# Expert layer: tokens finished in slot order, with scattered rows that carry residual, gain, gate and token number, and the last norm added into the output by accumulating DMAs

**Profile.** The page is one execution under the profiler, slowest core; times in us unless marked ns, Lnnn a source line. Parts: engine busy times, 40 slices in busy tenths (PEclk is TensorE's granted clock), DMA queues, the critical chain, the costliest instruction groups (busy, mean ns, idle before and its releaser), DMA issues. The chain is left out here.

```text
span 1283.1 us, 21371 instructions
## 1 busy us (share of the span) xinstructions
PE 981.0 (76%) x8174; PEld 575.3 (45%) x8174; DVE 773.7 (60%) x2243; ACT 564.3 (44%) x1016; POOL 335.8 (26%) x194
## 2 busy tenths in 40 slices
PE   5885999898898997998997999648998888405500
PEld 3553644444444444444444444425666666405500
DVE  3785375777756875767676883136666655501287
ACT  2300254664445662546653557326665555101122
POOL 4511016700136502147102100102000000077273
PEclk9997999999999999999999999978999998557855
DMA  9799650285610590700774200171003000354444
GB/s 314 191 293 241 100 96 1 76 119 57 121 34 2 135 114 16 140 2 33 143 76 72 51 3 2 50 212 33 17 18 148 2 1 2 60 118 143 154 122 117
DMA packets 93397, 116.24 MB, mean 91 GB/s; under 512 B 10670, under 2 KB 70903, under 8 KB 93168
## 3 DMA queue, kind: packets, MB, share of 16 engines
q1 hardware_dynamic: 83808, 102.50, 36.2%
q10 hardware_dynamic: 6416, 6.30, 1.7%
q0 software_dynamic: 3072, 6.07, 1.6%
HBM read 81.10 MB, written 35.68 MB: 91 GB/s over the span
## 5 line engine op out<-in xcount | busy, mean ns | idle before, releaser
L865 ACT ACTIVATE pt<-st_ps 128x1024 f32<-128x1024 f32 (+3 forms) x384 | 295.9, 810 | 210.1 <-PE st_ps L655 207.7
L1006 DVE CUSTOM_DVE_ANT_0 junk<-bank_ps,tri 128x128 bf16<-128x128 f32 (+3 forms) x512 | 244.9, 488 | 87.1 <-PE bank_ps L629 63.8
L629 PE MATMUL bank_ps<-ks,qs 96*128 96x512 bf16 (+3 forms) x619 | 200.4, 331 | 76.8 <-DVE mp L1010 29.3
L1010 DVE TENSOR_REDUCE mp<-bank_ps 128x1 f32<-128x512 f32 x256 | 176.9, 691 | 76.9 <-PE bank_ps L629 62.5
L655 PE MATMUL st_ps<-qs,ks 99*128 99x512 bf16 (+3 forms) x768 | 199.4, 326 | 0.9 <-ACT pt L865 0.7
L672 PE MATMUL o_ps<-pt,vp 128*17 128x256 f32 (+3 forms) x3072 | 182.4, 328 | 0.0
L629 PEld LDWEIGHTS bank_ps<-ks,qs 96*128 96x128 bf16 x619 | 59.6, 97 | 189.1 <-DVE mp L1010 73.6
L653 PE MATMUL st_ps<-after,ident 128*128 128x128 bf16 x512 | 102.3, 220 | 5.6 <-ACT pt L865 4.8
L490 POOL TENSOR_TENSOR xn<-xn,sw 128x512 f32<-128x512 f32 x16 | 20.3, 1267 | 306.6 <-DVEq L1052 306.6
L672 PEld LDWEIGHTS o_ps<-pt,vp 128*17 128x17 f32 x3072 | 68.3, 97 | 69.8 <-issue 33.1
L655 PEld LDWEIGHTS st_ps<-qs,ks 99*128 99x128 bf16 x768 | 74.0, 98 | 39.8 <-ACT pt L865 2.6
(11 more groups left out here) (222 smaller groups left out, 1678.2 us busy)
## 6 DMA issues: line engine op xcount, KB each, us to landing
qk_scratch<-part SPq DMA_DIRECT2D x16, 768.0 KB, 3.6
qs<-qk_scratch SPq DMA_DIRECT2D x96, 128.0 KB, 9.0
ks<-qk_scratch SPq DMA_DIRECT2D x96, 128.0 KB, 9.4
xn<-in_x SPq DMA_DIRECT2D x6, 1024.0 KB, 8.8
pt<-in_w_t SPq DMA_DIRECT2D x5, 1024.0 KB, 10.9
xb<-in_x SPq DMA_DIRECT2D x4, 1024.0 KB, 11.0
x<-xn SPq DMA_DIRECT2D x4, 1024.0 KB, 5.4
b_x<-x SPq DMA_DIRECT2D x32, 128.0 KB, 2.8
```

What stands on the lines that cost most here:

```text
L629: last = nc.tensor.matmul(bank, queries, ks[g][0:SROWS, j, k0:k0 + keys], start=True, stop=True)
L865: nc.scalar.activation(pt[:, s % PT_BUFS, 2 * h:2 * h + 2, off:HALF], st_ps[:, h, :, off:HALF], ACT.Exp, scale=DH ** -0.5).then_inc(exp_do ...
L1006: ins = nc.vector.tensor_tensor_reduce(out=junk[:, turn % 2, 0:keys], in0=bank_ps[:, turn % 2, 0:keys], in1=tri[:, HALF - keys:HALF], scal ...
L1010: ins = nc.vector.tensor_reduce(mp[:, row, 1:2], bank_ps[:, turn % 2, 0:keys], AX.X, ALU.max)
```

**Timings so far.**

| | before |
|---|---|
| median of 3 runs | 1288.76 us (1286.76 to 1296.15) |
| profiled execution, its own time | 1284.93 us |
| its span in the trace | 1283.1 us |
| PE busy | 981.0 us (76%) |
| DVE busy | 773.7 us (60%) |
| ACT busy | 564.3 us (44%) |
| POOL busy | 335.8 us (26%) |
| bytes moved | 116.24 MB, mean 91 GB/s |
| indirect DMAs, scatters and gathers | 32 and 32 |

**Reference program.**

```python
def _moe(x, wg, w1, b1, w2, b2):
    ...
    gates = softmax(xf @ wg); idx = argmax(gates)
    loc = running count of the token's expert; keep = loc < cap
    slot = where(keep, idx * cap + loc, E * cap)
    disp = zeros((E * cap, D)).at[slot].set(xf, mode='drop')
    h = einsum('ecd,edf->ecf', disp, w1) + b1
    y = einsum('ecf,efd->ecd', h, w2) + b2
    return where(keep, gate_val * y[slot], 0)
...
y1 = _ln(x + _mha(x, ...), ln1_g, ln1_b)
y2 = _ln(y1 + _moe(y1, ...), ln2_g, ln2_b)
...
h = _layernorm(x) * (1 + cb) + sb
x = x + gb * _L0_ffn_ref(h, ...)      # the output
```

**Patch.** The routing now also gives every over-capacity token one of the empty slots, so that each of the 4096 slots holds exactly one token and no zeros have to be written. Scattered rows have 514 numbers instead of 256: the residual, the gain of its batch entry, the gate (0 for a token over capacity) and the token's row number in the output. Each expert's result stays in PSUM, with the bias b12 added by a one-row matmul; VectorE multiplies it by the gate and adds the residual from there, and norm and gain follow in slot order, within the expert's turn. The result is added to the output in memory by four accumulating indirect DMAs per expert. The output already holds x2 plus shift, which GpSimd adds and SyncE stores during `batch_attention`. The second table, the gathers and the last loads of x2 are gone.

```diff
@@ batch_attention @@
             def load_x2(r):
                 if r >= 2:
                     sp.wait_ge(x2_free, r - 1)
+                    sp.wait_ge(x2_shifted, r - 1)
...
+            def store_x2(r):
+                sp.wait_ge(x2_shifted, r + 1)
+                for b in range(B):
+                    sp.dma_start(out_v[r][b], x2_out[r % 2][NP * b:NP * (b + 1), :, :]).then_inc(x2_stored[r % 2], 16)
...
-            for r in range(E):
-                sp.dma_start(slots[r], zero[:]).then_inc(zero_out, 16)
-            sp.wait_ge(zero_out, 16 * E)
...
+            def shifted(r):
...
+                nc.gpsimd.tensor_tensor(x2_out[r % 2][:], x2[r % 2][:], shift[:].unsqueeze(1).to_broadcast([P, IN_ROUND, D]),
+                                        ALU.add).then_inc(x2_shifted, 1)
...
+                if 3 <= r < 7:
+                    few = slice(8 * (r - 3), 8 * (r - 2))
+                    nc.gpsimd.tensor_copy(rows[:, few, GAIN:GAIN + D], gain[:].unsqueeze(1).to_broadcast([P, 8, D]))
@@ experts, SyncE @@
+            sp.wait_ge(scattered, 16 * TILES)
+            for e in range(E):
+                if e >= BUFS:
+                    sp.wait_ge(added[e % 2], ADDED * ((e - BUFS) // 2 + 1))
+                sp.dma_start(buf[e % BUFS][:], slots_v[e]).then_inc(buf_in[e % BUFS], 16)
@@ experts, TensorE @@
+            def multiply(e):
+                pe.wait_ge(t_read, KC * (e + 1))
+                if e >= 2:
+                    pe.wait_ge(p_read, R * (e - 1))
...
+                        product = p_ps[e % 2][u][:, (t % 2) * D:(t % 2 + 1) * D]
+                        nc.tensor.matmul(product, ones[:], b12[0:1, e, :], start=True, stop=False)
                         for k in range(KC):
...
+                            last = nc.tensor.matmul(product, rows_t[e % 2][:, k, t * P:(t + 1) * P], w12[:, e, k, :],
+                                                    start=False, stop=(k == KC - 1))
@@ experts, ScalarE @@
+            def normalise(e):
+                act.wait_ge(rstd_ready, 2 * e + 2)
+                if e >= 2:
+                    act.wait_ge(added[e % 2], ADDED * (e // 2))
...
@@ experts, GpSimd @@
             for t in range(TILES):
                 nc.gpsimd.indirect_dma_start(
                     out=slots_in, out_offset=bass.IndirectOffsetOnAxis(ap=to_i[:, t:t + 1], axis=0),
-                    in_=y_all[:, t, :], in_offset=None, bounds_check=E * CAP - 1, oob_is_err=False)\
-                    .then_inc(S["scattered"], 16)
-            ...
-            gather(0)
-            gather(1)
-            ...
+                    in_=rows[:, t, :], in_offset=None, bounds_check=E * CAP - 1, oob_is_err=False)\
+                    .then_inc(scattered, 16)
+            for e in range(E):
+                pool.wait_ge(final, e + 1)
+                for t in range(R):
+                    nc.gpsimd.indirect_dma_start(
+                        out=out, out_offset=bass.IndirectOffsetOnAxis(
+                            ap=buf[e % BUFS][:, t, TOKEN:TOKEN + 1].bitcast(I32), axis=0),
+                        in_=zn[e % 2][:, t, :], in_offset=None, bounds_check=B * T - 1, oob_is_err=False,
+                        compute_op=ALU.add).then_inc(added[e % 2], 16)
@@ experts, VectorE: routing of spilled tokens (each hand_over waits for its operations) @@
+            hand_over(nc.vector.tensor_scalar(taken[:], totals, float(CAP), None, ALU.min))
+            ...
+            hand_over(nc.vector.tensor_reduce(spill[:], spills[:], AX.X, ALU.add))
...
+            hand_over(nc.vector.tensor_tensor(slot[:], slot[:], kept[:], ALU.mult))
+            hand_over(nc.vector.tensor_tensor(to_i[:], to[:], slot[:], ALU.add))
@@ experts, VectorE: one expert @@
+            def weigh(e):
+                n = e % 2
+                if e >= 2:
+                    dve.wait_ge(normal, R * (e - 1))
...
+                        nc.vector.scalar_tensor_tensor(
+                            z[n][:, t, :], p_ps[n][u][:, (t % 2) * D:(t % 2 + 1) * D], buf[e % BUFS][:, t, GATE:GATE + 1],
+                            buf[e % BUFS][:, t, 0:D], ALU.mult, ALU.add).then_inc(p_read, 1)
...
+            def scale(e):
+                n = e % 2
+                dve.wait_ge(normal, R * (e + 1))
+                nc.vector.tensor_tensor(zn[n][:], zn[n][:], buf[e % BUFS][:, :, GAIN:GAIN + D], ALU.mult).then_inc(final, 1)
+
+            weigh(0)
+            invert(0)
+            for e in range(1, E):
+                weigh(e)
+                scale(e - 1)
+                invert(e)
+            scale(E - 1)
```

More of the change, by code:

```diff
@@ L1214, in batch_attention @@
         std = sb("b_std", [P, 2, 2, IN_ROUND])
-        zero = sb("b_zero", [P, 4 * D])
+        gain, shift, tokens = sb("b_gain", [P, D]), sb("b_shift", [P, D]), sb("b_tokens", [P, TILES], I32)
+        x2_out = [sb(f"b_x2_out_{n}", [P, IN_ROUND, D]) for n in range(2)]
         g2, b2, gb, sums32 = sb("b_g2", [P, D]), sb("b_b2", [P, D]), sb("b_gb", [P, D]), sb("b_sums32", [P, 3, P])
@@ L1281, in _ @@
                 sp.dma_start(sums32[:, n, :], ins[src]).then_inc(last_c_in, 16)
[L1282 to L1286, removed]
+            sp.dma_start(hold["order"][:], ins["order"].partition_broadcast(P)).then_inc(last_c_in, 16)
+            sp.dma_start(hold["earlier"][:].rearrange("p e f -> p (e f)"), ins["earlier"].partition_broadcast(P))\
+              .then_inc(last_c_in, 16)
+            sp.dma_start(tokens[:], ins["token"]).then_inc(last_c_in, 16)
+            def store_x2(r):
+                sp.wait_ge(x2_shifted, r + 1)
+                for b in range(B):
+                    sp.dma_start(out_v[r][b], x2_out[r % 2][NP * b:NP * (b + 1), :, :]).then_inc(x2_stored[r % 2], 16)
             for r in range(2, ROUNDS):
+                store_x2(r - 2)
                 load_x2(r)
@@ L1292, in _ @@
                     sp.dma_start(hold["b12_sb"][:], hold["b12"].partition_broadcast(P)).then_inc(last_w_in, 16)
+            store_x2(ROUNDS - 2)
+            store_x2(ROUNDS - 1)
             sp.wait_ge(last_c_in, LAST_CONSTS)
             sp.wait_ge(last_w_in, 16 * 2)
-            sp.wait_ge(zero_ready, 1)
-            slots = hold["slots_in"].rearrange("(r p t) d -> r p (t d)", p=P, t=4)
-            for r in range(E):
-                sp.dma_start(slots[r], zero[:]).then_inc(zero_out, 16)
-            sp.wait_ge(zero_out, 16 * E)
+            for n in range(2):
+                sp.wait_ge(x2_stored[n], 16 * B * ROUNDS // 2)
         @block.tensor
@@ L1531, in _ @@
                                         ALU.add).then_inc(hb_ready, 1)
+                if r == 0:
+                    pool.wait_ge(shift_in, SHIFT_IN)
+                    nc.gpsimd.tensor_tensor(gain[:], gb[:], g2[:], ALU.mult).then_inc(shift_ready, 1)
+                    nc.gpsimd.tensor_tensor(shift[:], gb[:], b2[:], ALU.mult).then_inc(shift_ready, 1)
+                    pool.wait_ge(shift_ready, 2)
+                shifted(r)
+                if r == 2:
+                    pool.wait_ge(last_c_in, LAST_CONSTS)
+                    nc.gpsimd.tensor_copy(hold["sums16"][:, 0:3, :], sums32[:])
+                    nc.gpsimd.memset(hold["sums16"][:, 3, :], 1.0)
+                    nc.gpsimd.memset(hold["ones"][:], 1.0)
+                    nc.gpsimd.tensor_copy(rows[:, :, TOKEN:TOKEN + 1].bitcast(I32), tokens[:].unsqueeze(2))
+                if 3 <= r < 7:
+                    few = slice(8 * (r - 3), 8 * (r - 2))
+                    nc.gpsimd.tensor_copy(rows[:, few, GAIN:GAIN + D], gain[:].unsqueeze(1).to_broadcast([P, 8, D]))
         @block.vector
@@ L1675, in experts @@
         ps = lambda name, shape: ctx.enter_context(nc.psum_tensor(name, shape, F32))
[L1676 to L1680, removed]
+        R = CAP // P
+        BUFS = 4
+        logits, rows, slots_in, out = hold["logits"], hold["rows"], hold["slots_in"], hold["out"]
+        order, earlier, sums16, ident, ones = (hold[n] for n in ("order", "earlier", "sums16", "ident", "ones"))
         w12, b12 = hold["w12_sb"], hold["b12_sb"]
         hots, hots16 = sb("e_hots", [P, E]), sb("e_hots16", [P, E], BF16)
-        stat = [sb(f"e_stat_{n}", [P, R, 2]) for n in range(2)]
         expo = sb("e_expo", [P, TILES, E])
@@ L1687, in experts @@
         sums = [sb(f"e_sums_{n}", [P, TILES, E]) for n in range(2)]
-        place, slot, to, frm = sb("e_place", [P, TILES]), sb("e_slot", [P, TILES]), sb("e_to", [P, TILES]), sb("e_from", [P, TILES])
-        to_i, frm_i = sb("e_to_i", [P, TILES], I32), sb("e_from_i", [P, TILES], I32)
-        rows = [sb(f"e_rows_{n}", [P, R, D]) for n in range(2)]
+        place, slot, to = sb("e_place", [P, TILES]), sb("e_slot", [P, TILES]), sb("e_to", [P, TILES])
+        to_i = sb("e_to_i", [P, TILES], I32)
@@ L1691, in experts @@
+        taken, rest, before = sb("e_taken", [P, E]), sb("e_rest", [P, 2, E]), sb("e_before", [P, 2, E])
+        pairs, steps = sb("e_pairs", [P, 2, E, E]), sb("e_steps", [P, E])
```

(135 more changed lines are left out.)

172 lines of the change are left out of this document (80 added, 92 removed).

**Forecast.** The chain after the second attention was taken to bound the kernel: scatters to 1172, first load to 1184, experts to 1240, then 4 and 9 us, ending 1253 to 1255 on the trace; median 1259 us, range 1244 to 1282.

**After the run.** The edit cost 4.6% of the run time.

The changed kernel takes 1348.13 us (1342.85 to 1351.72, 4 runs); the kernel before, timed with it, 1291.2 us. The ratio over all runs is 1.0457, with a 95% interval of 1.0419 to 1.0494 (the two medians alone give 1.044): 57 us slower, where 29 us faster was forecast. The profiled executions lie further apart than the medians, 66.4 us: that of the kernel before was a fast one (1284.93 us), that of the changed kernel the slowest of its four (1351.72 us). In the table, positions and lengths are read from these two.

The account below looks back on a forecast made before the run.

Parts of the forecast that it names:

- Work removed from the tail shortens the kernel: After the second attention: the tail is a chain, so removing the memory trip and second pass saves about 29 us.
- Scatters at GpSimd's pace although the rows are twice as long: First 32 scatters: GpSimd's issuing still sets the pace; start 1129, end 1172 us, about 205 GB/s, 0.6 of the engines.
- Routing longer by 6 us: Routing: a dozen more small dependent VectorE operations add some 6 us, so scatters start at 1129 us.
- First load and transposes 12 us: After the scatters: a first load of 1 MB and transposes at a cold clock take 12 us, to 1184.
- Eight experts at 7 us: Expert stage: each expert takes 7 us, a little over the VectorE round, ending at 1240 us.
- VectorE's round of 6.7 us: Inside each expert: one norm round without the x2 addition takes about 6.7 us, beside TensorE's about 6 us.
- Loads and accumulating writes compete: Expert stage: 1 MB loads and accumulating writes compete, putting each expert at 7 us, a little over the VectorE round.
- strongest way to the other side: Experts: accumulating rows land slowly, buffers come free late; 12 us per expert, 1299 us; slower by over 1% given 0.07.
- Additions on a mostly idle GpSimd cost nothing: Attention stage: the shift additions go to GpSimd, mostly idle there, and cost nothing.
- Four last scatters at 1.28 us each and their landing, 9 us: End of the kernel: the last four accumulating scatters at 1.28 us and their landing take 9 us.
- 4 us of VectorE's work: After the last expert, before its scatters: the last invert, normalise and scale take 4 us.

Follow-up runs that it names:

- all three edits: Changed kernel with bias over 128 rows, eight row buffers and GpSimd's new attention-stage work removed (shift left out): 1268.37 us, ratio 0.9856 to the kernel before.

**Why the prediction was wrong.**

The change was forecast to gain 29 us (1259 us) and cost 57 us (1348 us against 1291). The main cause is TensorE in the experts, which took 15.3 us for each expert where 7 were forecast. Four row buffers, which come free only when accumulating scatters have landed, leave TensorE waiting 15.0 and 12.5 us; each wait drops its clock to 1.2 GHz; and the one-row bias products delay the clock's return, so that five of the eight experts ran their products at 1.2 GHz. With eight buffers alone the kernel took 1296.5 us, with the bias spread over 128 rows alone 1314.8 us. A second, separate cause is GpSimd's new work in the attention stage (the shift added to x2, the gain copied into the rows), which holds VectorE up: with it away alone the kernel took 1328.6 us. With all three away it took 1268.4 us, 1.4% less than the kernel before; that kernel leaves the shift out, and with the shift back it took 1280.2 us, 0.6% less than before.

On the trace's clock the end was forecast at 1253 to 1255 us and came at 1349.5. Of these 95 us, 22 were lost before routing, 65 in the experts and 12 behind their last product; the pieces in between came out 3 us shorter than forecast.

- **"Work removed from the tail shortens the kernel"** (the tail is what follows the second attention, a chain of waits): it holds for the order of work. With bias, buffers and GpSimd's work put right, the time from the start of routing to the end is 151 us instead of 171.
- **Scatters at GpSimd's pace although the rows are twice as long**: right. 32 scatters and their landing took 43.3 us against 42.1, with the DMA engines at a mean share of 0.51 and 195 GB/s (205 and 0.6 were forecast). The forecast doubled the rows but quadrupled the 50 GB/s that a window of the profile before showed; its figure fits the bytes, 128 rows of 2056 bytes every 1.28 us. The window was too low: 128 rows of 1024 bytes at that pace are 102 GB/s.
- **Routing longer by 6 us**: 4.3 us.
- **First load and transposes 12 us**: 10.5 us from the last landing to the first product (1192.6 to 1203.1).
- **Eight experts at 7 us**: the step that failed. TensorE worked on them from 1201.2 to 1323.8 us, 15.3 us for each, its waits included. The forecast let VectorE's round of 6.7 us set the pace and put TensorE at 6 us, at the full clock throughout. These 6 us are what bias products of 128 rows gave at the full clock (6.06 us from one expert's transposes to the next). With one-row products it is 7.6 us at the full clock and 14.4 at 1.2 GHz. In the kernel before the same stage had the full clock 4 us after its start, and the forecast carried that over to other instructions and to a stage with gaps.
- **The Trainium skill on the clock.** The page "TensorE: Matmul & The Clock Gate", section "What's actually happening", says that the gate's level follows how busy TensorE has recently been. By that rule the clock should have risen in the changed kernel's last stretch: 41 us without a gap, at 1.2 GHz all the time. This trace does not bear that out; with 128 rows in the bias products the clock rose. Which property of the one-row products matters was not tried.
- **"Loads and accumulating writes compete"**: this put the DMA's cost in the wrong place. It is no matter of bandwidth but of a dependency: the load for expert 4 waits for the scatters of expert 0, then takes 7.2 us itself, and since TensorE turns the rows of the next expert before it multiplies the present one, it stops with work at hand. The forecast's strongest way to the other side named the buffers that come free late, at 12 us for an expert and 1299 us; it missed the clock.
- **"Additions on a mostly idle GpSimd cost nothing"**: wrong by some 12 to 18 us. The first norm operation rose from a mean of 473 ns to 822, and three late rounds of the batch attention from 30 or 31 us to 35 or 36. With additions and copies away the mean was 474 ns; with the additions alone put back beside the other two edits it was 669 ns and cost 12 us. The page "SBUF — State Buffer" of the Trainium skill, section "Who interferes with whom", says that a VectorE instruction with two SBUF inputs contends with a GpSimd instruction that reads SBUF, as the second input comes through a read interface that both share. The trace agrees: the norm operation, with the rows and the norm's gain g1 as inputs, ended only after GpSimd's addition, while the one-input statistics ran at 0.41 us beside it. The trace of the kernel before showed it already, in GpSimd's one addition of each round:

```profile
915.58 2.37 POOL L1530 TENSOR_TENSOR b_hb<-b_h,b_bias_out 128x1024 f32<-128x1024 f32 x1 [23.65 <-DVE y_all L1613]
...
916.89 1.60 DVE L1605 TENSOR_TENSOR b_pr<-b_pr,b_total 128x512 f32<-128x512 f32 x1
```

  This two-input product, 0.69 us elsewhere, took 2.00 us beside the addition at 868 us, 1.60 us beside those at 916 and 941 us and 0.80 us beside the next three. So two more GpSimd operations in a round had a price that could be read beforehand.
- **Four last scatters at 1.28 us each and their landing, 9 us, behind 4 us of VectorE's work**: 25.7 us from the last product to the end. The pace was taken from scatters that do not accumulate; accumulating ones take 1.85 us each. And eight of them are left then and not four, as VectorE scales expert 6 only after it has weighed expert 7. The slower pace also lies in each of the two waits for buffers (an estimate from the two paces and landings: 4 x 0.57 + 1.4 = 3.7 us a wait). With the other causes away, the 32 accumulating scatters, 59 us without a gap, bound the tail, and as plain writes they gave 10 us back.

Open: 3.3 of the 21.7 us before routing were there already at 848 us, ahead of anything that the change added there. None of the seven other profiled executions has them, six of which have the same code up to there, so they are probably not the change's. Of each slower round of the attention, 3.2 us is VectorE's hold on the norm operations; the remaining 1 to 3 us, with a lower granted clock beside it (0.66 and 0.83 in some windows), was only read from the trace.

**What to carry to other kernels.**

- A TensorE duration holds only at the granted clock and for the shape that it was measured with. Before a forecast puts a stage at the full clock, look for what will make gaps in it (here: buffer reuse behind a scatter that must land, in-order transposes of the next tile) and for products with few rows; here a bias added by a one-row product was dearer than one spread over 128 rows with weights 1/128.
- A low busy share makes an engine look free, but work put on GpSimd beside a loop in which VectorE sets the pace is to be priced by what it does to VectorE's two-input operations: here 2.8 us of addition and 2.1 us of copy made two norm operations 3.2 us longer in a round.
- Follow each buffer to the event that frees it, and sum that loop (last use, issue of scatters, landing, load) before calling a stage bound by an engine: here 4 x 1.85 + 3.7 to 4.8 + 6.3 to 7.2 us for one reuse.

**What the runs showed of the hardware.**

- One-row fp32 products (1x128 weights, 256 columns) delayed the rise of the granted clock. With them in every tile, seven blocks of transposes were run between experts at 1.2 GHz (in the changed kernel, with eight buffers, and with GpSimd's work away). At the end of four of these, or within 1 us of it, the clock rose, 15 to 20 us after TensorE had begun; after the other three it did not, in stretches of 29, 41 and 41 us without a gap. Once up, it stayed up through 48 us of the same mix. With 128-row products in their place it rose 6 to 8 us after TensorE's first work, in all three stretches of the kernel with that edit alone.
- They are also slower at the full clock. In the timelines an expert's bias and row products for one tile start 1.69 us apart with one row and 1.3 us apart with 128 rows, though both have six instructions:

```profile
1237.19 1.13 PE L1789 MATMUL e_p_ps<-w_sb,e_rows_t 128*128 128x256 f32 x4
1238.25 0.69 PE L1787 MATMUL e_p_ps<-held_b_sb,ones 1*128 1x256 f32 x2
1238.88 1.13 PE L1789 MATMUL e_p_ps<-w_sb,e_rows_t 128*128 128x256 f32 x4
```

```profile
1202.18 1.03 PE L1792 MATMUL e_p_ps<-w_sb,e_rows_t 128*128 128x256 f32 x4
1203.05 0.59 PE L1790 MATMUL e_p_ps<-held_b_sb,ones 128*128 128x256 f32 x2
1203.48 1.03 PE L1792 MATMUL e_p_ps<-w_sb,e_rows_t 128*128 128x256 f32 x4
```

  The first three lines are of the kernel with eight buffers, the others of the one with all three edits.
- An accumulating indirect scatter of 128 rows of 1 KB takes GpSimd 1.55 us (1.85 us from one to the next) and lands in 3.8 us; the plain one takes 0.97 us (1.28) and lands in 2.4.
- A GpSimd addition of 128x1024 numbers, 2.81 us beside VectorE's two-input operations and 2.35 us elsewhere, made a VectorE operation with two SBUF inputs wait until it had ended; a copy of 2.10 us behind it prolonged the wait.
